# Two-layer transformer kernel: low parts of second-layer queries subtracted by VectorE, and one row of six PSUM banks in the first layer

### What is the reference?

```python
x = _layernorm(x + _L0_attn_ref(x, ...))     # causal, softmax over 2048 keys
x = _layernorm(x + _L0_ffn_ref(x, ...))      # fp4_linear(silu(gate) * up)
x = _layernorm(x + _L1_attn_ref(x, ...))     # below
x = _layernorm(x + _L1_ffn_ref(x, ...))      # softmax gate, 8 experts

def _L1_attn_ref(x, Wq, bq, Wk, bk, Wv, bv, Wo, bo):
    B, N, D = (2, 256, 128)
    H, G = (16, 4)
    HD = D // H
    b, n, d = x.shape
    hpg = H // G
    q = (x @ Wq.T + bq).reshape(b, n, G, hpg, HD)
    k = (x @ Wk.T + bk).reshape(b, n, G, HD)
    v = (x @ Wv.T + bv).reshape(b, n, G, HD)
    scores = jnp.einsum('bqghd,bkgd->bghqk', q, k) / jnp.sqrt(jnp.float32(HD))
    attn = jax.nn.softmax(scores, axis=-1)
    y = jnp.einsum('bghqk,bkgd->bqghd', attn, v).reshape(b, n, d)
    return y @ Wo.T + bo
```

### What does the change do?

For second-layer queries of chunks 1 to 3 (24 items: 3 chunks, 4 groups, 2 pairs) ScalarE writes only the part that is to be subtracted, scaled by a 0/1 column, and VectorE then computes (bank + bias) - part from PSUM. The bank is released by VectorE where it was released by ScalarE. Queries of chunk 0 and all keys stay with GpSimd. From the first score of the first layer on, scores and side items turn through one row of six banks (6, 7, 0, 1, 2, 3); before that score the side items keep banks 0 to 3, and in the second layer the row is that of before.

```diff
-        SIDE_BANKS, SCORE_BANKS = (0, 1, 2, 3), (6, 7)
-        ALL_BANKS = (5, 6, 7, 0, 1, 2, 3)
+        SIDE_BANKS = (0, 1, 2, 3)
+        ROW = ((6, 7, 0, 1, 2, 3), (5, 6, 7, 0, 1, 2, 3))
...
-        IN_PARTS = ("q0", "k0")
-        BY_POOL = ("q1", "k1")
+        def by_pool(item):
+            return item[0] == "k1" or item[0] == "q1" and item[2] == 0
+
+        def in_parts(item):
+            return item[0] in ("q0", "k0") or item[0] == "q1" and not by_pool(item)
...
-        uses, turn, shared = [1] * 4 + [0] * 4, 0, False
+        uses, turn, row = [1] * 4 + [0] * 4, 0, SIDE_BANKS
...
-            shared = shared or is_score and step[1] == 1
-            if shared:
-                bank = ALL_BANKS[turn % len(ALL_BANKS)]
-                turn += 1
-            elif is_score:
-                bank = SCORE_BANKS[len(bank_of_score) % len(SCORE_BANKS)]
-            else:
-                bank = SIDE_BANKS[len(bank_of_side) % len(SIDE_BANKS)]
+            if is_score and row != ROW[step[1]]:
+                turn, row = 0, ROW[step[1]]
+            bank = row[turn % len(row)]
+            turn += 1
...
                 # ScalarE
-                if kind in IN_PARTS:
+                if in_parts(item):
                     full()
-                    if by_dma(item):
+                    if kind == "q1":
+                        g, _, it, pair = item[1:]
+                        i = nc.scalar.activation(Q1[:, it, pair, :], bank, ACT.Identity, bias=bq_low[:, pair, g:g + 1],
+                                                 scale=low_q)
+                    elif by_dma(item):
...
                 # VectorE
-                if by_dma(item):
+                if kind == "q1":
+                    g, _, it, pair = item[1:]
+                    q = Q1[:, it, pair, :]
+                    v.scalar_tensor_tensor(q, bank, bq13[:, pair, g:g + 1], q.bitcast(f32), ALU.add, ALU.subtract).then_inc(free, 1)
+                elif by_dma(item):
```

More of the change, by code:

```diff
@@ L299, in build, with on_act @@
         ON_ACT = ("xT", "wqT", "wupT", "fold_q", "fold_o", "v0", "wgT", "wuT", "wdT", "w1T", "on0", "on1", "xq",
-                  "hqT", "x2T", "x3T", "gwT", "shift") + BY_POOL
+                  "hqT", "x2T", "x3T", "gwT", "shift")
+        def on_act(item):
+            return item[0] in ON_ACT or by_pool(item)
         def of_parts(item):
@@ L459, in facing @@
                     while here is not None and out[j][2] % 2 != here and near < APART:
-                        j = next(n for n in range(j + 1, len(out)) if out[n][0] in ("max", "row_max") + BY_POOL)
+                        j = next(n for n in range(j + 1, len(out)) if out[n][0] in ("max", "row_max", "q1", "k1"))
                         near = near + 1 if out[j][0] == "max" and out[j][5:] == out[i][5:] else APART
@@ L522, in __init__ @@
                 self.units = kinds.count("scores")
-                self.heads = sum(k in IN_PARTS for k in kinds)
-                self.tails = sum(k in BY_POOL for k in kinds)
+                self.heads = sum(in_parts(s) for s in steps)
+                self.tails = sum(by_pool(s) for s in steps)
                 self.rstd = sum(k in ("y0", "down", "y1", "stats") for k in kinds)
@@ L612, in walk @@
                 for step in steps:
-                    heads += step[0] in IN_PARTS
+                    heads += in_parts(step)
                     if by_dma(step):
@@ L890, in walk @@
                     side_item(step, n, k)
-                    if kind in BY_POOL:
+                    if by_pool(step):
                         tails += 1
@@ L938, in side_item @@
                     nc.scalar.activation(H[:, item[1], :], bank[:, 0:FF], ACT.Tanh, scale=0.5).then_inc(gated, 1)
-                if kind not in ON_ACT:
+                if not on_act(item):
                     return
                 full()
-                if kind in BY_POOL:
+                if by_pool(item):
                     t = tails_at[0]
@@ L1226, in side_item @@
                 kind = item[0]
-                if kind in ON_ACT:
+                if on_act(item):
                     return
@@ L1383, in walk @@
                         continue
-                    if kind in IN_PARTS:
+                    if in_parts(step):
                         cnt.heads += 1
@@ L1394, in walk @@
                         continue
-                    mine = kind not in ON_ACT
+                    mine = not on_act(step)
                     if kind in QUANTS and step[-1] > 0:
@@ L1409, in walk @@
                         side_item(step, n, k, cnt)
-                        if kind not in ON_ACT:
+                        if not on_act(step) and kind != "added":
                             own, own_kind = k, kind
```

### What does the profiler show before the change?

The page is one execution under the profiler, slowest core; times in us unless marked ns, Lnnn a source line. Parts: engine busy times, 40 slices in busy tenths (PEclk is TensorE's granted clock), DMA queues, the critical chain, the costliest instruction groups (busy, mean ns, idle before and its releaser), DMA issues.

```text
span 1400.1 us, 19133 instructions
## 1 busy us (share of the span) xinstructions
PE 1272.8 (91%) x6337; PEld 556.0 (40%) x6337; DVE 1051.3 (75%) x2243; ACT 830.0 (59%) x1633; POOL 183.2 (13%) x299
## 2 busy tenths in 40 slices
PE   5699989999999965899999999999999999999885
PEld 3354445445443432433333433343433334334332
DVE  4667886887654558678888888899788888989423
ACT  3234436455455420178888666788666787788760
POOL 5110111103020120100000113000111000000033
PEclk8669999999999976689999999999999999999995
DMA  4110100000000000000000000000000000000000
GB/s 105 24 24 23 23 1 4 21 23 1 1 1 1 1 1 0 0 1 1 1 1 1 1 1 8 1 2 1 1 1 9 1 1 2 1 1 1 1 8 8
DMA packets 10738, 10.85 MB, mean 8 GB/s; under 512 B 2856, under 2 KB 7520, under 8 KB 10640
## 3 DMA queue, kind: packets, MB, share of 16 engines
q1 hardware_dynamic: 9632, 8.84, 2.5%
q0 software_dynamic: 1008, 0.79, 0.3%
HBM read 3.66 MB, written 1.05 MB: 3 GB/s over the span
## 4 chain that ended last, share of the span: by engine, by line
PE 72%; DVE 16%; ACT 4%; issue 4%; POOL 2%; SPq 1%; DMA 1%; DVEq 0%; POOLq 0%; ACTq 0%
PE ps L819 24%; PE ps L800 15%; PE ps L720 10%; DVE MP L1260 7%; PE ps L796 6%; PE ps L725 3%; PE ps L782 2%; ACT PR L1016 2%; PE ps L716 2%; PE ps L749 1%; DVE ps L1257 1%; PE ps L731 1%; PE ps L760 1%; PE ps L685 1%; POOL qc L1102 1%
## 5 line engine op out<-in xcount | busy, mean ns | idle before, releaser
L1016 ACT ACTIVATE PR<-ps 128x512 f32<-128x512 f32 (+2 forms) x1344 | 697.8, 587 | 371.7 <-PE ps L796 193.9
L1260 DVE TENSOR_REDUCE MP<-ps 128x1 f32<-128x512 f32 x1216 | 764.0, 682 | 141.9 <-PE ps L720 91.8
L819 PE MATMUL ps<-PR,V 128*32 128x512 f32 (+2 forms) x2688 | 433.8, 602 | 1.0 <-POOL PR L1095 0.6
L720 PE MATMUL ps<-KO,Q 64*128 64x512 f32 x1024 | 385.9, 467 | 18.3 <-DVE MP L1260 11.1
L800 PE MATMUL ps<-Q,KO 64*128 64x512 f32 x1024 | 340.9, 446 | 8.8 <-DMA Q<-MR 5.8
L800 PEld LDWEIGHTS ps<-Q,KO 64*128 64x128 f32 x1024 | 160.6, 186 | 292.9 <-issue 137.2
L720 PEld LDWEIGHTS ps<-KO,Q 64*128 64x128 f32 x1024 | 174.2, 191 | 101.2 <-DVE MP L1260 38.0
L725 PE MATMUL ps<-KO,QO 96*128 96x512 f32 (+2 forms) x320 | 125.5, 434 | 24.9 <-DVE QO L1241 10.0
L796 PE MATMUL ps<-QO,KO 97*128 97x512 f32 (+3 forms) x320 | 140.5, 453 | 3.6 <-DMA QO<-MR 2.4
L819 PEld LDWEIGHTS ps<-PR,V 128*32 128x32 f32 (+1 forms) x2688 | 74.1, 115 | 126.2 <-issue 59.9
L796 PEld LDWEIGHTS ps<-QO,KO 97*128 97x128 f32 x320 | 60.7, 196 | 129.7 <-ACT PR L1016 81.4
(11 more groups left out here) (191 smaller groups left out, 796.5 us busy)
## 6 DMA issues: line engine op xcount, KB each, us to landing
QO<-Q SPq DMA_DIRECT2D x72, 64.0 KB, 2.0
Q<-MR SPq DMA_DIRECT2D x64, 2.0 KB
result<-V SPq DMA_DIRECT2D x4, 256.0 KB, 2.3
H<-in_L_attn_wq SPq DMA_DIRECT2D x1, 512.0 KB, 3.5
HQT<-in_L_attn_wo SPq DMA_DIRECT2D x1, 512.0 KB, 5.9
ew<-in_L_ffn_expert_w POOLq DMA_DIRECT2D x1, 512.0 KB, 4.3
bq<-in_L_attn_bq POOLq DMA_DIRECT2D x12, 0.1 KB, 3.5
wd<-in_L_ffn_w_down SPq DMA_DIRECT2D x1, 176.0 KB, 4.8
```

The source lines that it names most:

```text
L720: last = nc.tensor.matmul(bank[:, :], Q1[rows, buf, h // 2, q * P:(q + 1) * P], KO1[rows, g, kc * QC:(kc + 1) * QC], start=True, stop=True)
L819: nc.tensor.matmul(dst, VO[layer][:, kt, g, :], PR[:, u % NP_RING, q0:QC], start=kt == 0, stop=kt == key_tiles(layer, c) - 1).then_inc(pv_ ...
L1016: nc.scalar.activation(PR[:, u % NP_RING, q0:QC], ps[:, bank_of_score[u], q0:QC], ACT.Exp, scale=SCALE[layer]).then_inc(exp_done, 1)
L1260: v.tensor_reduce(MP[:, buf, h, q, kc:kc + 1], bank[:, 0:w], AX, ALU.max).then_inc(free, 1)
```

### How fast was the old version?

| | |
|---|---|
| median of 3 runs | 1398.73 us (1397.93 to 1403.2) |
| the profiled execution | 1401.86 us, span 1400.1 us |
| PE busy | 1272.8 us (91%) |
| DVE busy | 1051.3 us (75%) |
| ACT busy | 830.0 us (59%) |
| POOL busy | 183.2 us (13%) |
| chain that ended last | PE 72%, DVE 16%, ACT 4%, issue 4%, POOL 2% |

### Did it help?

The kernel needs nearly the same time, 0.4% less.

The changed kernel took 1395.63 us (median of 19 runs, 1394.08 to 1397.13), the kernel before 1399.77 us in the runs beside it (19 runs). The ratio is 0.996, 95% interval 0.9952 to 0.9967: 4.1 us less, real but inside the half per cent.

The account below looks back on a forecast made before the run. It took TensorE and VectorE as almost level in the second layer, and TensorE as setting the first layer's steady stretches. 1398.7 + 4 (subtraction) - 6 (row) gave 1397 us, range 1384 to 1409.

Parts of the forecast that it names:

- the half per cent: Whole kernel: a change within 0.5% of the time before, chance 0.40; faster by more had 0.33, slower by more 0.27.
- +4 us for the subtraction: Second layer, 600 to 1300 us: net cost of 24 VectorE subtractions, 16.3 us of work partly absorbed or given back.
- -6 us for the row: Six banks let TensorE run ahead where it waits for VectorE's chains and between the layers: about -6 us.
- VectorE level with TensorE in the second layer: Four reductions 2.43 us, matmul round 2.38 us; VectorE has slack only where TensorE does other work, 2.20 us idle there.
- half of the added work: Second-layer queries: half of VectorE's added 16.3 us should fall into idle time beside the query matmul.
- The gain from ScalarE's relief: Second layer: ScalarE loses 24 copies, 17.5 us; exponentials that come earlier give back part of the added VectorE work.
- GpSimd's part of the queries: Second layer: GpSimd loses 24 subtractions of 1.28 us, for which nobody waited.
- The in-order wait for ScalarE: At each of 24 subtractions VectorE waits for ScalarE's low part, behind up to four exponentials; at worst 1 us each.
- that worst case: Wait of 1 us at each of 24 subtractions and all of their 0.68 us counting: some 1420 us, 1410 with half.

### Why was the prediction right in its sum and wrong in two of its terms?

**The main cause.** The change saves 4.1 us, and the row of six banks in the first layer is what saves it: with the row alone the kernel took 0.9972 of the time before (interval 0.9959 to 0.9985), 3.9 us less, against 0.996 for both parts. Both kernels make the same 1344 exponentials on ScalarE in the same order, so the times between the n-th and the m-th of them compare like work with like. The gain does not hang on the clock: in a stretch of the first layer in which TensorE's clock was full in all four traces (257 to 379 us before), the same 96 exponentials took 121.8 us before and with the subtraction alone, and 119.8 to 119.9 us with the row alone and with both parts.

The forecast was 1397 us, and 1395.6 came. Its terms were +4 us for the subtraction and -6 us for the row. The first was too large by some 2 to 3 us and the second by about 2, and the two errors nearly cancel: that the sum came so close is in part luck.

**VectorE level with TensorE in the second layer: right, and sharper than forecast.** The prediction read four reductions at 2.43 us against a round of matmuls at 2.38 us and concluded that VectorE has slack only beside the query matmul. The changed kernel at such a place (timeline: start, us, engine, line, and in brackets the idle time before and its releaser):

```profile
1227.22 1.89 DVE L1274 TENSOR_REDUCE MP<-ps 128x1 f32<-128x512 f32 x3 [0.26 <-PE ps L726]
...
1228.09 1.10 PE L722 MATMUL ps<-XT,WQ 128*128 128x512 f32 x2 [0.25 <-ACT PR L1026]
...
1229.27 0.81 ACT L926 ACTIVATE Q<-ps,bq_low,const 128x512 fp32r<-128x512 f32 x1
...
1230.21 0.75 DVE L1249 SCALAR_TENSOR_TENSOR Q<-ps,bq,Q 128x512 fp32r<-128x512 f32 x1 [1.11 <-ACT Q L926]
```

```profile
1231.30 0.26 DVE L1299 RECIPROCAL OR<-ps 128x16 f32<-128x16 f32 x1 [0.34 <-PE ps L737]
1231.59 0.29 DVE L1300 TENSOR_TENSOR ON<-ps,OR 128x128 f32<-128x128 f32 x1
...
1231.92 9.06 DVE L1274 TENSOR_REDUCE MP<-ps 128x1 f32<-128x512 f32 x15
```

In the kernel before, VectorE idled 2.20 us at this place. Now the same hole holds 1.11 us of waiting for ScalarE, 0.75 us of work, and 0.34 us that is still idle: 2.20 us again. In the kernel before the next reductions began so:

```profile
1236.28 4.28 DVE L1260 TENSOR_REDUCE MP<-ps 128x1 f32<-128x512 f32 x7
```

From the start of the query matmul to there it is 3.83 us both times (1232.45 to 1236.28 before, 1228.09 to 1231.92 after). Behind it come 15 reductions in 9.06 us without a gap, so there is no idle time close by in which a delay could be caught up.

**The subtraction's cost: the term of +4 us was too large.** The prediction let half of the added work fall into idle time. Nearly all of it did. Where the clock was full in both traces, the changed kernel lost 0.76 us on the kernel before in one stretch with four queries (687 to 774 us) and 0.11 to 0.14 us in each of five others with ten queries (802 to 859, 886 to 975, 1004 to 1062, 1113 to 1179, 1207 to 1273 us): 1.4 us for 14 of the 24 queries. Counted in steps of 16 exponentials, each step in the traces of any kernel with the subtraction and any without it that have full clock there, it is 1.3 us for 22 queries; the work is 18.0 us for 24. Two queries stay out of this count; near one of them, at 1190 us, the changed kernel took 0.95 us more than the kernel before and had a drop of the clock that the kernel before did not have.

The edge of the hole is close behind. With the subtraction made twice the kernel took 1.0073 of the time before instead of 0.996, 16 us more for 17.8 us more work. At the place that answers to the one above, the second pass fills the idle time and more:

```profile
1239.45 0.74 DVE L1250 SCALAR_TENSOR_TENSOR Q<-ps,bq,Q 128x512 fp32r<-128x512 f32 x1
1240.22 0.26 DVE L1300 RECIPROCAL OR<-ps 128x16 f32<-128x16 f32 x1
```

It has 0.34 us of room for 0.74 us; the exponentials behind it came some 0.34 us later, and 0.66 us later at queries where no transposes stand beside. At full clock this makes 7.1 us for 17 queries, which added 12.6 us of work; the rest of the 16 us comes where the clock falls. So the first 0.75 us was nearly free, and the next cost over half of its length in the program and nearly all of it in the time.

**The gain from ScalarE's relief: wrong.** The prediction counted on exponentials that come earlier to give a part back. With the removed pass put back on ScalarE, 24 times 0.736 us and 17.7 us in all, the kernel took 0.9938 of the time before (interval 0.9922 to 0.9953), not slower than the changed kernel with its 0.996. At full clock the pass cost 0.23 us in one stretch (687 to 774 us) and nothing that can be read elsewhere. ScalarE, busy 67 to 76 us of every 100 between 700 and 1100 us in the changed kernel, sets next to nothing there. Of GpSimd's part of the queries the prediction said that nobody waits for it, and in the trace of the kernel before, from 600 to 1350 us, no engine does.

**The in-order wait for ScalarE: seen, and nearly harmless.** The prediction feared 1 us at each of the 24 places and put that worst case at 1420 us. By its own terms, 24 times 1 us and 24 times 0.68 us with the 6 us of the row taken off, it is 1433 us; the stated 1420 does not add up, and neither came near. VectorE did wait 19.0 us for ScalarE in sum, 0.8 us each, but the stretches around these places took 1.4 us more for 14 queries, wait and work together: at the place above, the wait lies in time in which VectorE sat idle before.

**The row: size nearly right, place wrong.** The prediction put -6 us on places where TensorE waits for VectorE's chains and on the passage between the layers. The row gave about 4 us, and none of it in the passage: the same 398 matmuls and 243 VectorE instructions took 160 us there before and after, and from the last exponential of the first layer to the first of the second it was 104.8 us before, 104.9 us with the row alone and 104.9 us with both parts. VectorE is busy 106 us of those 160 and walks its list in order; that banks which let TensorE run ahead of it do not shorten that list is the likely reason, and was not tested by itself. The gain came in the first layer, where 1525 matmuls took 396 us for 400. Of the 6.5 us between the two profiled executions another 2.3 us lie behind the last exponential, where the instructions are the same and the granted clock was 0.67 before and 0.76 after; with the row alone it was 0.63 and that tail the longest, 44.1 us. That part goes with the clock and cannot be put down to the row.

**What the row does: banks in common, not a third bank for the scores.** The waits alone suggest the latter. The weight loads of the score matmul, 50 to 380 us, in the kernel before and after:

```profile
PEld ps L796 <- ACT PR L1016: 50.2, 72, 0.8
...
PEld ps L796 <- issue: 30.7, 47, 1.6
```

```profile
PEld ps L802 <- issue: 56.7, 82, 1.6
...
PEld ps L802 <- ACT PR L1026: 22.8, 30, 0.8
```

27 us of waiting for the exponential are gone. But the sum of both rows is 80.9 us before and 79.5 us after: the wait has changed its name. And with three banks given to the scores and three left to the side items the kernel took 1423.7 us, 1.0158 of the time before, while a common row of only five banks took 1.0009. With three banks for the side items the matmul for the maxima waits 9.7 us for VectorE's reductions between 50 and 480 us, in place of 3.0 us. The side items need more than three banks, then, and the scores must need their third only at times, which a common row lends. That last step is the reading that fits these runs; a row in another order, or side items that run further ahead where no score stands between them, were not tried apart. It has its price: in the changed kernel a score matmul can stand behind a reduction, as before it could not (timeline, 329 us):

```profile
329.78 0.38 PE L802 MATMUL ps<-QO,KO 97*128 97x256 f32 x1 [0.88 <-DVE MP L1271]
```

**What stays open.** With the subtraction alone and the old banks the median was 1408.2 us, ratio 1.0029 (1.0011 to 1.0048), so the two parts do not add up: 0.9972 times 1.0029 is 1.0001, and 0.996 was measured. In its trace the excess is two steps of 3.5 us near 1200 and 1310 us, where the granted clock was 0.83 and 0.86, while the kernel before had 1.00 and 0.97 there. Its three runs at a mean clock of 0.936 or more took 1397.7 to 1400.3 us, the other nine, at 0.931 or less, 1406.8 us and more. What makes the clock fall there without the row was not found. The row alone ran mostly at another clock than both parts, too: ten of its 11 runs at a mean of 0.930 to 0.932, all 19 of the changed kernel at 0.937 to 0.939, with medians of 1398.5 and 1395.6 us, and the kernels before beside them at 1401.8 and 1399.8 us. So between the 4.1 us of both parts and the 3.9 us of the row alone no share of the subtraction can be told from zero, and its 1.4 us in stretches of full clock do not show in the medians.

### What carries over to other kernels?

An engine that is busy 87% can still take work for next to nothing, here 1.4 us for 14 passes of 0.75 us, if the work is put where its neighbour keeps it waiting; measure the hole in the timeline, for a second helping of the same size may cost most of its length: 16 us for 17.8 us here, by the medians. Buffers in one common row can serve two users better than a fixed division: a common six took 0.996 to 0.997 of the time of 2 and 4, and the division into 3 and 3 took 1.016; but before giving one user more, ask what the other loses, since a wait that vanishes from one row of the profile may only have moved to another. And compare two kernels by windows that hold the same work, or by the start of the n-th of a kind of instruction, and not by busy shares.

### What did the runs show of the hardware?

Differences of a few us in this kernel can be as much a matter of TensorE's granted clock as of the program. From the first to the last exponential the granted clock moved between full speed and one half, 2.4 and 1.2 GHz, at other places in each trace; the changed kernel's windows of 100 us between 600 and 1300 have 0.98 to 1.00, the kernel before has 0.97 to 1.00 and not in the same ones. Two programs that are the same up to the 320th exponential, the changed kernel and the one with the subtraction made twice, reached it at 596.7 and 591.4 us. A single trace therefore cannot carry a verdict on 4 us; stretches in which both clocks are full can. The Trainium skill, TensorE: Matmul & The Clock Gate, "Part 1: The HAM clock gate (the "warmup" mystery)", says that the gate has these two levels, that activity releases it, and that its course varies from run to run of one kernel; the traces here agree on the two levels and on the variation.
